# Input products four pairs ahead, a new order for the first rows, and six more rows of partial sums in layer 0

## What was changed

Input products run four pairs ahead (`LEAD`). So that their bank comes free, VectorE copies each product from the bank to a part of `g` that is not written yet, and weighs it from there (all but the first and the last pair). Both loads of the first x pairs and the weights are issued ahead of the adjacency. Pair 1 has a bank and a buffer of its own, pair 2 a buffer of its own. In the opening the order on each engine is written out by hand; the doubled identity is made by ScalarE. ScalarE copies the transposed pairs 1 to 4 behind rows 0 to 3, and from row 5 on between the two halves of an odd row. From row 24 on a burst has up to seven steps, and three units of partial sums, of chunks 4 and 3, reach to row 20 instead of 18.

```diff
+LEAD = 4
 UNITS = PARKED + (...
-                  (4, 1, 6, 18), (4, 0, 6, 18), (3, 0, 0, 18), (3, 1, 0, 18))
+                  (4, 1, 6, 18), (4, 0, 6, 20), (3, 0, 0, 20), (3, 1, 0, 20))
...
-        while len(steps) < BURST and u < len(UNITS) and at < min(UNITS[u][3], there):
+        while len(steps) < (BURST if j < T - 2 * LEAD else BURST + 1) and u < len(UNITS) and at < min(UNITS[u][3], there):
...
+        def hT_of(i):
+            first = part(6 * CW, KT * C) if i == 1 else slots[:, 5].rearrange("p a c -> p (a c)")
+        def x_pair(i):
+            return slots[:, 0 if i == 2 else 1 + i % 2]
+        def y0_parked_at(i):
+            return g[:, 2 * i + 2:2 * i + 4].rearrange("p j h c -> p (j h c)").bitcast(F32)
+        def bank_in(i):
+            return partial_bank if i == 1 else input_bank
...
# SyncE
-            sp.dma_start(x_pairs[:, 0], x_in_pairs[0]).then_inc(x_pair_in[0], 16)
+            for i in range(2):
+                sp.dma_start(x_pair(i), x_in_pairs[i]).then_inc(x_pair_in[i], 16)
+            for i, w in enumerate((wr, wd)):
+                sp.dma_start(w_in_raw[:, i], w.rearrange("(k p) n -> p k n", p=P)).then_inc(w_in_loaded, 16)
             for k in range(2 * T):
...
-                if k == 0:
-                    for i, w in enumerate((wr, wd)): ...
                 if k == 2:
-                    sp.dma_start(x_pairs[:, 1], x_in_pairs[1]).then_inc(x_pair_in[1], 16)
+                    sp.dma_start(x_pair(2), x_in_pairs[2]).then_inc(x_pair_in[2], 16)
# GpSimd
+            rsqrt_var(1)
+            pool.wait_ge(ident2_made, 1)
             for j in range(T):
-                if j > 0 and j % 2 == 0 and j // 2 + 1 < T // 2:
-                    rsqrt_var(j // 2 + 1)
+                if j > 2 and j % 2 == 0 and j // 2 + LEAD < T // 2:
+                    rsqrt_var(j // 2 + LEAD)
...
# TensorE
-            input_product(0)
-            for i in range(T // 2):
-                if i > 0:
-                    pe.wait_ge(g0_made, weighed(2 * i + 1))
-                    if i + 1 < T // 2:
-                        transpose_h(i + 1)
+            transpose_h(1)
+            input_product(0)
+            input_product(1)
+            pe.wait_ge(g0_made, weighed(0))
+            stream(0)
+            transpose_h(2)
+            input_product(2)
+            pe.wait_ge(g0_made, weighed(1))
+            stream(1)
+            transpose_h(3)
+            partial_burst(1, bursts[1])
+            input_product(3)
+            transpose_h(4)
+            input_product(4)
+            for i in range(1, T // 2):
+                pe.wait_ge(g0_made, weighed(2 * i + 1))
                 for b in range(2):
...
                     stream(j)
+                    if i + LEAD < T // 2:
+                        if b == 0:
+                            transpose_h(i + LEAD)
+                        else:
+                            input_product(i + LEAD)
...
                     partial_burst(j, bursts[j])
-                    if b == (i == 0) and i + 1 < T // 2:
-                        input_product(i + 1)
# ScalarE
+            copy_hT(0)
             for j in range(T):
...
                 convert(j, 0)
+                if j > LEAD and j % 2 and (j - 3) // 2 + LEAD < T // 2:
+                    copy_hT((j - 3) // 2 + LEAD)
                 convert(j, 1)
-                if j % 2 == 0:
-                    copy_hT(j // 2)
+                if j < LEAD:
+                    copy_hT(j + 1)
# VectorE, from pair 2 on (the opening is written out: pairs 0 to 5)
-                lower_pair(i)
-                norm_pair(i + 1)
-                ... take_partial ...; weigh(2 * i + 1, 2); ... take_partial ...
+                    lower_pair(i + LEAD - 1)
+                    var_pair(i + LEAD)
+                    scale_pair(i + LEAD)
+                    ... take_partial ...
+                    weigh_degrees(2 * i + 1, 2)
+                    weigh(2 * i + 1, 2)
+                    park_y0(i + LEAD - 1)
+                    ... take_partial ...
+            def park_y0(i):
+                dve.wait_ge(y0_done, i + 1)
+                V.tensor_copy(y0_parked_at(i), bank_in(i)[:, :]).then_inc(y0_parked, 1)
```

More of the change, by code:

```diff
@@ L195, in build @@
         slots = sb("slots", [P, 6, KT, C], F32)
-        x_pairs = slots[:, 1:3]
         park_y0 = slots[:, 0].rearrange("p a c -> p (a c)")
@@ L199, in build @@
             .rearrange("p (w s k n) -> p w s k n", w=2, s=2, k=KT)
-        hT = slots[:, 5].rearrange("p a c -> p (a c)").bitcast(F16) \
-            .rearrange("p (s k b n) -> p s k b n", s=2, k=KT, b=2)
+        def hT_of(i):
+            first = part(6 * CW, KT * C) if i == 1 else slots[:, 5].rearrange("p a c -> p (a c)")
+            return first.bitcast(F16).rearrange("p (s k b n) -> p s k b n", s=2, k=KT, b=2)
+        def x_pair(i):
+            return slots[:, 0 if i == 2 else 1 + i % 2]
+        def y0_parked_at(i):
+            return g[:, 2 * i + 2:2 * i + 4].rearrange("p j h c -> p (j h c)").bitcast(F32)
         x_third = slots[:, 0:2].rearrange("p s k c -> p (s k) c")
@@ L242, in build @@
         radicand = sb("radicand", [P, CT], F32)
+        pair_mean = sb("pair_mean", [P, 2, 2, 2], F32)
+        pair_var = sb("pair_var", [P, 2, 2], F32)
+        pair_root = sb("pair_root", [P, 2, 2], F32)
         power = sb("power", [P, P], F32)
@@ L263, in build @@
         partial_bank, input_bank = bank[6], bank[7]
-        wmax_all = partial_bank[:, P:P + 1]
+        wmax_all = bank[0][:, P:P + 1]
         maxes_all = input_bank[:, P:P + 4]
+        def bank_in(i):
+            return partial_bank if i == 1 else input_bank
         def parking(u):
@@ L284, in build @@
         proj_in = sem("proj_in")
-        x_pair_in = [sem("x_pair_in0"), sem("x_pair_in1")]
+        x_pair_in = [sem("x_pair_in0"), sem("x_pair_in1"), sem("x_pair_in2")]
+        ident2_made = sem("ident2_made")
+        y0_parked = sem("y0_parked")
         stage_in = [sem(f"stage_in{s}") for s in range(STAGES)]
@@ L406, in _ @@
                     .then_inc(stage_in[k % STAGES], 16)
-                if k == 0:
-                    for i, w in enumerate((wr, wd)):
-                        sp.dma_start(w_in_raw[:, i], w.rearrange("(k p) n -> p k n", p=P)).then_inc(w_in_loaded, 16)
                 if k == 2:
-                    sp.dma_start(x_pairs[:, 1], x_in_pairs[1]).then_inc(x_pair_in[1], 16)
+                    sp.dma_start(x_pair(2), x_in_pairs[2]).then_inc(x_pair_in[2], 16)
             sp.wait_ge(a8_made, 2 * T)
@@ L514, in _ @@
                         load_diag_part(0)
+                    if layer == 3 and i == 0:
+                        more(1)
                     if layer > 1 or i > 0:
                         store_x(*before, 0)
-                    more(1)
+                    if layer < 3 or i > 0:
+                        more(1)
                     if layer > 1 or i > 0:
@@ L571, in store_partial @@
                     pool.dma_start(partial_dram[v], partial_out[:, v % 2, :]).then_inc(partial_stored[v % 2], 16)
+            pool.wait_ge(power_made, 1)
             rsqrt_var(0)
+            rsqrt_var(1)
+            pool.wait_ge(ident2_made, 1)
             for j in range(T):
-                if j > 0 and j % 2 == 0 and j // 2 + 1 < T // 2:
-                    rsqrt_var(j // 2 + 1)
+                if j > 2 and j % 2 == 0 and j // 2 + LEAD < T // 2:
+                    rsqrt_var(j // 2 + LEAD)
+                if j == 0:
+                    rsqrt_deg(0)
                 pool.wait_ge(a8_made, 2 * j + 2)
@@ L580, in _ @@
                 pool.tensor_tensor(at, at, ident2[:, :], ALU.subtract, saturate=False).then_inc(diag_added, 1)
-                if j < 2 or j % 2:
+                if j % 2:
                     rsqrt_deg(j)
                 if j == 0:
-                    rsqrt_var(1)
+                    rsqrt_var(2)
+                if j == 1:
+                    rsqrt_var(3)
+                    rsqrt_var(4)
+                if j == 3:
+                    rsqrt_var(5)
                 if j == T - 1:
@@ L699, in transpose_h @@
                 pe.wait_ge(h_made, i + 1)
+                if i > 1:
+                    pe.wait_ge(y0_parked, 1 if i == 2 else i)
                 for k in range(KT):
                     for b in range(2):
-                        last = nc.tensor.transpose(input_bank[:, (k * 2 + b) * P:(k * 2 + b + 1) * P],
-                                                   x_pairs[:, i % 2, b, k * P:(k + 1) * P], ident[:, :])
+                        last = nc.tensor.transpose(bank_in(i)[:, (k * 2 + b) * P:(k * 2 + b + 1) * P],
+                                                   x_pair(i)[:, b, k * P:(k + 1) * P], ident[:, :])
                 last.then_inc(hT_done, 1)
@@ L707, in input_product @@
                 pe.wait_ge(hT_low, i + 1)
+                if i % (T // 4) == 0:
+                    pe.wait_ge(w_in_made, i // (T // 4) + 1)
                 for b in range(2):
@@ L710, in input_product @@
```

(120 more changed lines are left out.)

10 lines of the change are left out of this document (1 added, 9 removed).

## What the kernel has to compute

```python
h = maximum(layernorm(x), 0)
A = adj + eye; deg = A.sum(1); dinv = rsqrt(deg)          # layer 0
y = concat(h[:2048] @ weightr, h[2048:] @ weightd)
x = x + leaky_relu((dinv[:, None] * A * dinv[None, :]) @ y + b0)
# layers 1 to 3: h of the new x, (scaled adj [+ eye]) @ h @ W + b, none / tanh / relu, x = x + that
```

## Where the time went without the edit

| what | value |
|---|---|
| time, median of 3 runs | 940.23 us (939.45 to 941.87) |
| the profiled execution | 939.1 us, span 937.1 us, granted clock 0.998 |
| TensorE busy | 909.9 us, 97% |
| VectorE busy | 518.9 us, 55% |
| ScalarE busy | 327.3 us, 35% |
| GpSimd busy | 145.7 us, 16% |
| TensorE busy in 0 to 10, 10 to 20, 20 to 30, 30 to 40 us | 1.46, 5.43, 8.34, 7.56 us |
| TensorE busy in 40 to 60 us | 19.52 us |

### One profiled run, no edit

How to read it: one execution, slowest core, us unless ns; L and a number is a source line. 1 busy time by engine, 2 the same in 40 slices (tenths; PEclk the granted TensorE clock), 3 DMA queues, 4 the chain that set the end, 5 groups by cost and what they waited for, 6 DMA issues and landing times.

```text
span 937.1 us, 11794 instructions
## 1 busy us (share of the span) xinstructions
PE 909.9 (97%) x4614; PEld 454.0 (48%) x4614; DVE 518.9 (55%) x1102; ACT 327.3 (35%) x455; POOL 145.7 (16%) x179
## 2 busy tenths in 40 slices
PE   4899999999999999999999999999999999999997
PEld 2455455445444454545545454554545444554544
DVE  4555444447898966675846346373655652333416
ACT  5777777743553222131312225142333410010101
POOL 2112222133223001020111021222110100000000
PEclk9999999999999999999999999999999999999999
DMA  9999999977775765634452376566565298666431
GB/s 369 388 376 378 380 376 379 389 248 278 288 254 200 299 225 218 252 123 170 154 223 95 128 276 221 180 227 203 181 223 158 58 319 318 181 214 190 161 109 45
DMA packets 83366, 221.48 MB, mean 236 GB/s; under 512 B 21360, under 2 KB 60784, under 8 KB 62832
## 3 DMA queue, kind: packets, MB, share of 16 engines
q1 hardware_dynamic: 73616, 183.52, 55.5%
q0 software_dynamic: 5888, 33.56, 9.3%
q10 hardware_dynamic: 3808, 3.67, 1.2%
HBM read 159.91 MB, written 56.62 MB: 231 GB/s over the span
## 4 chain that ended last, share of the span: by engine, by line
PE 70%; DMA 14%; DVE 7%; ACT 5%; issue 2%; POOL 1%; ACTq 0%; SPq 0%; DVEq 0%
PE bank L890 58%; DMA arena<-in_adj 13%; PE bank L840 7%; PE bank L718 4%; ACT field L954 3%; DMA field<-s_slabs 1%; DVE stats L1125 1%; DVE arena L1308 1%; ACT arena L1004 1%; DVE field L1358 1%; DVE arena L1379 1%; DVE field L1362 1%; DVE arena L1324 1%; POOL root L633 0%; ACT field L1019 0%
## 5 line engine op out<-in xcount | busy, mean ns | idle before, releaser
L890 PE MATMUL bank<-field 128*128 128x512 fp8e4 x2688 | 585.0, 379 | 2.1 <-DMA field<-s_slabs 1.0
L890 PEld LDWEIGHTS bank<-field 128*128 128x128 f16 x2688 | 262.5, 98 | 315.4 <-DMA field<-s_slabs 1.5
L718 PE MATMUL bank<-field 128*128 128x512 fp8e4 x1024 | 231.4, 384 | 1.1 <-DVE field L1172 1.1
L718 PEld LDWEIGHTS bank<-field 128*128 128x128 f16 x1024 | 101.0, 99 | 117.0 <-issue 5.0
L954 ACT ACTIVATE field<-arena,tiny 128x2048 fp8e4<-128x2048 f32 x64 | 128.1, 2001 | 50.8 <-DMA arena<-in_adj 50.7
L1411 DVE TENSOR_TENSOR arena<-bank,arena 128x512 f32<-128x512 f32 x48 | 32.9, 690 | 155.3 <-PE bank L890 108.5
L1058 ACT ACTIVATE arena<-arena,pooled_unit 128x512 f16<-128x512 f32 x47 | 32.6, 718 | 172.0 <-DVE arena L1411 107.8
L1050 ACT COPY arena<-bank 128x512 f32<-128x512 f32 x36 | 20.4, 582 | 186.8 <-PE bank L890 186.8
L1416 DVE SCALAR_TENSOR_TENSOR arena<-arena,pooled_unit 128x512 f16<-128x512 f32 x47 | 34.3, 751 | 65.6 <-ACT arena L1058 65.6
L1004 ACT ACTIVATE arena<-arena,ln_bias,ln_scale 128x256 f32<-128x256 f32 x88 | 45.6, 589 | 69.1 <-DVE ln_bias L1336 69.1
L840 PE MATMUL bank<-slots,arena 128*128 128x256 f16 x576 | 67.0, 273 | 0.7 <-DVE arena L1526 0.7
(11 more groups left out here) (112 smaller groups left out, 553.2 us busy)
## 6 DMA issues: line engine op xcount, KB each, us to landing
arena<-in_adj SPq DMA_DIRECT2D x64, 1024.0 KB, 6.9
field<-s_slabs SPq DMA_DIRECT2D x60, 1024.0 KB, 5.6
s_slabs<-field POOLq DMA_DIRECT2D x24, 1024.0 KB, 4.4
arena<-x_between_layers SPq DMA_DIRECT2D x24, 512.0 KB, 5.2
x_between_layers<-arena SPq DMA_DIRECT2D x22, 512.0 KB, 3.3
s_slabs<-field SPq DMA_DIRECT2D x4, 1024.0 KB, 5.0
raw_blocks<-field SPq DMA_DIRECT2D x4, 1024.0 KB, 9.4
field<-raw_blocks SPq DMA_DIRECT2D x4, 1024.0 KB, 6.5
```

The costliest lines, as they stand in the source:

```text
L718: done = nc.tensor.matmul(bank_[:, :], g[:, j, s, c * P:(c + 1) * P], columns(ch, j), start=(first and s == 0), stop=(last and s == 1))
L890: done = nc.tensor.matmul(bank[BANK_OF[k]][:, :], t_at(layer, b)[:, T_PLACE[k], q, h, :], rhs[:, CHUNKS[layer - 1][b] * CT + q, :], start= ...
```

## Measured

Run time went up by 0.82%.

The changed kernel takes 948.4 us (median of 20 runs, 941.0 to 956.6) against 940.6 us (20 runs, 936.0 to 946.4). The ratio is 1.0082, with a 95% interval of 1.0059 to 1.0104, or +7.7 us (5.5 to 9.8); three of the changed kernel's 20 runs, over 1.5% above its fastest, are left out of the ratio. The profiled execution of the changed kernel is at the fast end of its spread (942.8 us, span 940.9); the one of before took 939.1 us (span 937.1). So the two traces show 3.8 us of the 7.7. Runs of one kernel spread over 10 to 16 us.

The account below looks back on a forecast made before the run. Layer 0 was taken as bound by TensorE and incoming adjacency together. Gains of 1.6 (row 30) and 2.6 us (partial sums), 4.2 at most, less 1.5 for stopped adjacency, gave -2.7 us: 937.3 us, range 934.0 to 941.0.

Parts of the forecast that it names:

- its sum of -2.7 us: Whole kernel: -4.2 us upper bound of gain plus 1.5 us for the adjacency's stop.
- Layer 0 is paced by TensorE and by the incoming adjacency at once.: Layer 0: TensorE and adjacency from HBM both set the pace; ScalarE's conversions waited 44 times for adjacency, 41.9 us in all.
- TensorE's lag of 1.6 us: End of layer 0's rows: TensorE turns to row 30 at about 204.8 us, VectorE's last weighting ends at 203.2.
- The opening chain stays serial, row 2 starts near 37 us.: Opening: pair 1's stream starts near 37 us instead of 32.9, with three more products done, saving some 2 us.
- The adjacency stops for some 1 to 2 us.: Opening: ScalarE waits for transposes of pairs 3 and 4, stopping loads and shifting the last data as much; counted +1.5 us.
- The start of row 30 can gain 1.6 us.: End of layer 0's rows: row 30 can start at most 1.6 us earlier, as the last data arrives unchanged.
- Six rows of partial sums taken out of the chunks behind are worth 2.6 us.: Behind layer 0's rows: freed TensorE time takes 12 matmuls of 0.219 us out of later chunks, gaining 2.6 us.
- The rest of the kernel is unchanged work.: Everything else: unchanged work on a TensorE that hardly waits, so no term in the sum.
- The strongest rival: Opening blocks ScalarE 6 to 7 us, adjacency falls back, last weighting near 209 us, kernel about 943.5; chance of slower 0.12.

## Afterwards

### Why the prediction was wrong

It forecast 937.3 us, faster by 3 (its sum of -2.7 us gives 937.5), and the kernel takes 948.4 us, 7.7 us more. The loss has three parts that add up along the way from the kernel before to the changed one. The lead of four pairs with its new opening alone costs +3.5 us (1.0 to 5.9); the forecast had 1.6 gained and 1.5 lost, so nothing. The six rows of partial sums on top of it bring +5.5 us in all; the forecast had them at -2.6. The new order of SyncE's issues in layer 3 brings +7.7 us; the forecast had nothing for it. The last two steps, 2.0 and 2.2 us, are smaller than what the times can tell apart (about 3.5 us, an estimate from their intervals) and rest on the traces. The largest part by the medians, and the main cause, is that the adjacency comes later while layer 0 has little slack against it: the tenth half row is converted 3.9 to 4.8 us later in all six traces with the lead, and with one load held back in the kernel before, so that the tenth half row was converted 5.25 us later, the time rose by 5.3 us (3.1 to 7.4).

- **Layer 0 is paced by TensorE and by the incoming adjacency at once.** Right, and the most useful reading of it. The held-back load shows the adjacency's part: a rise of under 1 us, which TensorE alone as the limit would give, is excluded. Whether TensorE's lag of 1.6 us softens such a delay stays open, as 3.1 to 7.4 us holds 3.6 as well as 5.25.
- **The opening chain stays serial, row 2 starts near 37 us.** It started at 36.46 us. The new opening gives TensorE 3.9 us less idle time in the first 20 us (10.8 us busy against 6.9), and takes most of that back by 60 us: 14.2 against 15.9 us busy in 20 to 40 us, 17.6 against 19.5 in 40 to 60 us. Part of the 15.9 is a slower clock (0.83 granted in 30 to 40 us, 1.00 in the changed kernel).
- **The adjacency stops for some 1 to 2 us.** The size was too small, and the cause named, ScalarE waiting for TensorE, is only part of it. ScalarE waits 2.01 us and 1.36 us for TensorE's transposes of pairs 2 and 3 (the forecast named 3 and 4) before it goes on converting. This is its timeline in the changed kernel, 20 to 40 us:

```profile
21.75 0.60 ACT L1004 ACTIVATE slots<-bank 128x512 f16<-128x512 f32 x1 [2.01 <-PE bank L733]
22.24 1.99 ACT L997 ACTIVATE field<-arena,tiny 128x2048 fp8e4<-128x2048 f32 x1
...
27.67 0.60 ACT L1004 ACTIVATE slots<-bank 128x512 f16<-128x512 f32 x1 [1.36 <-PE bank L733]
28.17 1.99 ACT L997 ACTIVATE field<-arena,tiny 128x2048 fp8e4<-128x2048 f32 x1
...
37.38 2.00 ACT L997 ACTIVATE field<-arena,tiny 128x2048 fp8e4<-128x2048 f32 x1 [1.24 <-DMA arena<-in_adj]
```

  The tenth conversion, the last line, started at 33.44 us in the kernel before: 3.9 us lost. The loads did fall back, as the stretch of 25 to 30 us shows (last column GB/s; the kernel before moved 407 there). The row is the changed kernel's:

```profile
25.00:30.00 5.00, 3.50 (x19) 1.57 (x16) 3.87 (x14) 3.64 (x4) 1.77 (x3) 1.00 0.84 261
```

  Part of the 3.9 us are x pairs that are now loaded earlier and need no loading later: three pairs of 256 KB are some 2 us at 380 GB/s, an estimate. In the profiled runs 1.7 us were left at the end. The waits are not needed for the delay. In three other kernels with the same lead (the copies of pairs 3 and 4 moved behind the next half row; layer 3's order put back; that order and the partial sums put back) ScalarE waited 0.0 to 0.4 us for TensorE behind its first copy, yet the tenth conversion started at 37.8 to 38.2 us. There the very first one started at 9.8 to 10.3 us, against 9.14 in the changed kernel and 7.81 in the kernel before: both first x pairs and the weights are now issued ahead of the adjacency. How the delay splits between these loads and ScalarE's waits stays open. It also stays open how much of the later last conversion (205.3 to 208.2 us in the seven variants, 199.8 and 201.5 in the two profiled kernels) is the execution's and how much the code's: the kernel before with only the partial sums changed, which loads in the same order, ended its last conversion at 205.3 us. So the size of this part is taken from the medians, +3.5 us, and not from a trace.
- **The start of row 30 can gain 1.6 us.** It gained nothing: 204.93 us against about 204.8. The room was TensorE's lag, and the data came later by as much. The lag had a use that the forecast passed over: without it TensorE waits for the last pairs. In the kernel with the lead alone it waited 3.25 us before rows 30 and 31, and their 24 matmuls took 6.78 us instead of 5.35, at a granted clock of 0.67 in 210 to 215 us.
- **Six rows of partial sums taken out of the chunks behind are worth 2.6 us.** This is the step that failed outright: forecast at -2.6 us, it cost time. The stretch behind is not paced by TensorE but by VectorE, although TensorE is shown busy for nearly all of it. From VectorE's last copy of a partial sum to the block of 48 matmuls near 300 us there are 83.7 to 83.8 us in all four traces with the old partial sums, and 83.1 us in all five with the new. That is 0.6 us for 12 matmuls, and the rest appears as a wait for VectorE that grows from 0.4 to 2.1 us. Behind its last copy, and a wait of 0.5 us right after it that both kernels have, VectorE waited for TensorE once more before that block in the kernel before, 1.48 us. In the changed kernel this wait is gone, so none is left that more freed matmuls could shorten. In the kernel before:

```profile
227.99 1.29 DVE L1379 TENSOR_TENSOR arena<-bank,arena 128x512 f32<-128x512 f32 x2 [1.48 <-PE bank L718]
```

  The 12 matmuls cost time where they were put, as the last sum now ends behind row 31. The last copy starts 14.5 to 14.6 us behind the last conversion in three traces with the lead, against 11.5 and 12.9 with the old partial sums; without the lead it is 15.6 against 12.9 and 12.1. Put alone into the kernel before, the six rows made it 3.7 us slower (2.1 to 5.4).
- **The rest of the kernel is unchanged work.** Unchanged work, but not in unchanged order. The diff also moves a slab load in layer 3 ahead of two stores of x, which the prediction passed over. With that alone put back the kernel took 945.0 us, +5.5 us instead of +7.7, each against its own runs of the kernel before. The time from the block of 48 matmuls near 300 us to the end is 641.8 to 643.8 us in the four traces with the new order and 640.0 to 640.7 in the five with the old. TensorE's wait for a slab near 760 us is 2.1 to 2.3 us with the new order and 0.3 to 1.0 with the old.
- **The strongest rival** named, ScalarE blocked in the opening for 6 to 7 us and 943.5 us, had the right side and the right place of the largest part, a stream of adjacency that falls back. Its size and cause were off: ScalarE stood 3.4 us, and where it hardly stood, the stream was as late. The lead alone took 943.2 us, near the rival's time; that the numbers meet is in part luck.

### What to carry to other kernels

Before work is moved out of a stage, find the engine that paces it: measure from a fixed event to a fixed event in several traces, and don't take a TensorE that is 97% busy as proof that it is TensorE. When a stream of loads paces a stage, be wary of anything put ahead of it or ahead of the work that frees its buffers, other loads as well as waits for an engine that waits for others: a load held back near 30 us, so that its conversion came 5.25 us later, cost 5.3 us (3.1 to 7.4) at the end. A queue that issues in order passes a wait on to everything behind it: a load that must wait, put ahead of a store that is ready, delays whoever needs that store.

### What the runs showed of the hardware

The load rate of one and the same stream varies from execution to execution more than the effects looked for. The last conversion ended between 199.8 and 208.2 us in nine traces. The kernel before and the same kernel with other partial sums from row 24 on, the same program until then, started the second half of row 23 at 149.00 and 153.04 us. Much of what lies behind repeats where the code is the same: the 83 us from VectorE's last copy to the block of matmuls within 0.1 us, and the 640 us from there to the end within 0.7 us with the old order of SyncE. So a difference of 0.6 us in 83 can be read from single traces, where 12 to 20 runs leave the times uncertain by about 2 us.

A wait of TensorE can cost more than its length, and not always. Four traces have a wait of 2.1 to 2.3 us near 760 us; in three of them the granted clock fell (22 matmuls took 6.52 us in one of these), in the fourth it did not (4.92 us).
